# Layer 0's attention with four output banks in two sets, and its side products and transfers in a new order

**Trace summary.** One profiled execution on the slowest core, in us unless ns is written; L12 is line 12 of the kernel. 1 busy time (PEld: TensorE's weight loads), 2 busy tenths in 40 slices (PEclk: granted clock), 3 DMA queues, 4 the chain that ended last, 5 costly groups with the idle time before them and its releaser, 6 DMA issues. The chain is left out here.

```text
span 5234.3 us, 68874 instructions; the slowest of 8 cores (5088.2 to 5234.3 us)
## 1 busy us (share of the span) xinstructions
PE 4066.5 (78%) x21906; PEld 1744.4 (33%) x22146; DVE 2364.8 (45%) x3711; ACT 2087.3 (40%) x2350; POOL 624.9 (12%) x690
## 2 busy tenths in 40 slices
PE   0777808888888778737956667666699999999999
PEld 0333303333333233313433113321244444444444
DVE  1444414545455555536685443745133333333332
ACT  0334407667666666621143433533222222222222
POOL 1000011111111211200033131322100000000000
PEclk9988958889988888868977558855799999999887
DMA  5555585565665655544722333224421101110100
GB/s 110 121 140 140 155 152 174 168 206 185 197 200 170 204 196 163 190 149 147 213 100 66 79 91 115 88 57 105 136 78 39 39 31 39 39 39 31 39 22 27
DMA packets 383907, 607.29 MB, mean 116 GB/s; under 512 B 177416, under 2 KB 287624, under 8 KB 367688
## 3 DMA queue, kind: packets, MB, share of 16 engines
q1 hardware_dynamic: 362008, 473.88, 30.0%
q0 software_dynamic: 21552, 128.99, 8.6%
HBM read 418.29 MB, written 205.46 MB: 119 GB/s over the span
## 5 line engine op out<-in xcount | busy, mean ns | idle before, releaser
L847 ACT ACTIVATE b_ex<-b_sc 128x1024 bf16<-128x1024 f32 x1024 | 991.2, 1037 | 490.7 <-PE b_sc L745 247.2
L770 PE MATMUL b_oo<-b_ex,b_v 128*128 128x512 bf16 (+8 forms) x2401 | 659.8, 361 | 183.6 <-DVE b_ea L901 152.0
L1844 PE MATMUL g_pgu<-g_wg,g_xq 128*128 128x512 fp8e4 x2048 | 500.1, 388 | 23.5 <-DMA g_wu<-h_wu 19.5
L1844 PE MATMUL g_pgu<-g_wu,g_xq 128*128 128x512 fp8e4 x2048 | 499.6, 388 | 0.7 <-DVE g_gu L1945 0.7
L1945 DVE TENSOR_TENSOR g_gu<-g_pgu,g_sg 128x512 f32<-128x512 f32 x256 | 176.7, 691 | 676.2 <-PE g_pgu L1844 676.1
L1872 PE MATMUL g_pd<-g_wd,g_hT 128*128 128x512 fp8e4 x2048 | 467.0, 391 | 1.1 <-DVE g_hT L1923 1.1
L729 PE MATMUL b_sc<-b_q,b_k 64*128 64x512 bf16 (+3 forms) x2432 | 428.4, 370 | 33.7 <-DVE b_t L864 29.0
L1906 ACT ACTIVATE g_sg<-g_pgu,g_sga 128x512 f32<-128x512 f32 x256 | 175.8, 687 | 662.9 <-PE g_pgu L1844 662.9
L770 PEld LDWEIGHTS b_oo<-b_ex,b_v 128*128 128x128 bf16 x2528 | 169.1, 99 | 376.4 <-issue 354.5
L1872 PEld LDWEIGHTS g_pd<-g_wd,g_hT 128*128 128x128 bf16 x2048 | 204.9, 100 | 257.7 <-issue 61.8
L1844 PEld LDWEIGHTS g_pgu<-g_wu,g_xq 128*128 128x128 bf16 x2048 | 204.0, 100 | 254.6 <-issue 50.5
(11 more groups left out here) (203 smaller groups left out, 5534.6 us busy)
## 6 DMA issues: line engine op xcount, KB each, us to landing
b_wf<-wg POOLq DMA_DIRECT2D x32, 1024.0 KB, 8.7
b_wf<-wu POOLq DMA_DIRECT2D x32, 1024.0 KB, 8.6
b_wf<-wd POOLq DMA_DIRECT2D x32, 1024.0 KB, 8.3
h_v<-a_v SPq DMA_DIRECT2D x64, 384.0 KB, 4.5
b_v<-h_v SPq DMA_DIRECT2D x32, 768.0 KB, 9.3
h_t<-b_rsb SPq DMA_DIRECT2D x32, 768.0 KB, 5.7
b_t<-h_t SPq DMA_DIRECT2D x32, 768.0 KB, 8.4
f_lr<-h_uq SPq DMA_DIRECT2D x192, 128.0 KB
```

The lines of the kernel that those rows point to most:

```text
L770: ins = pe.matmul(o_[:, a:b], tab[:, ci * 192 + 64 * h:ci * 192 + 64 * h + 128], ex[u % NA][:, h * 512 + a:h * 512 + b], start=(ci == 0), ...
L847: a.activation(ex[u % NA][:], sc[u % 2][:], AT.Exp, scale=0.125).then_inc(ex_ok, 1)
L1844: ins = pe.matmul(pgu[bank][:], xqT[G % 2][:, k * 512 + r * 128:k * 512 + (r + 1) * 128], w_[:, k * INNER + c * 512:k * INNER + (c + 1) * ...
```

**Starting point.**

| | us |
|---|---|
| runs of the kernel before, median of 2 | 5270.5 (5191.17 and 5349.84) |
| the profiled execution, its own time | 5235.79 |
| its span on the slowest core (core 0) | 5234.3 |
| spans of all cores | 5088.2 to 5234.3 |
| busy on core 0: PE, DVE, ACT, POOL | 4066.5, 2364.8, 2087.3, 624.9 |
| the exponentials of this stage, first to last start | 785.3 to 2266.2 |

**Computes.**

```python
xn = layernorm(x)                                    # x: 16 x 2048 x 1024
q, k, v = proj(Wq, bq), proj(Wk, bk), proj(Wv, bv)   # b h s 64
idx = clip(pos[None, :] - pos[:, None], -20, 20) + 20
attn1 = einsum("bhqd,bhkd->bhqk", q, k)
attn2 = einsum("bhqd,qkd->bhqk", q, rel_k[idx])
attn = softmax((attn1 + attn2) / 8, axis=-1)
w1 = einsum("bhqk,bhkd->bhqd", attn, v)
w2 = einsum("bhqk,qkd->bhqd", attn, rel_v[idx])
s = (w1 + w2).transpose(0, 2, 1, 3).reshape(B, S, E) @ Wo.T + bo
```

**Modification.** The three rotating banks and the bank for side products become four banks in two sets of two. A query tile uses one set, and the side products use the set that the current tile leaves idle: `rel` the second set during tile 0, `flip` the first set during tile 1, `band` the first set during tile 3. Their units move accordingly. VectorE copies a tile's banks out at its third unit after the tile's end, behind the mask, in place of the first. The fills of the position table are split over two stretches of units, the weight work is spread over the pair, the queries are loaded on their own ahead of keys and values, and the queue of transfers is put in another order. `b_of` gets a second buffer. The diff is cut to its core; the rest renames banks and semaphores to match.

```diff
     NA = 4
-    FLIP_AT, REL_AT, BAND_AT = (20, 22), (24, 26, 28, 30), (38, 40, 42, 44)
-    INV_AT, FAR_AT, FILL_AT = 14, 33, 46
+    REL_AT, FLIP_AT, BAND_AT = (8, 9, 11, 12), (26, 28), (50, 52, 54, 56)
+    EV_AT, INV_AT, FAR_AT = 2, 23, 14
+    FILL_AT = [k for k in range(31, 39) for _ in range(2)] + [k for k in range(45, 53) for _ in range(2)]
...
         sc = [pr.psum(ps, f"b_sc{i}", [128, 1024]) for i in range(2)]
-        oo = [pr.psum(ps, f"b_oo{i}", [128, 512]) for i in range(3)]
-        rp = pr.psum(ps, "b_rp", [128, 512])
-        rpb = rp[:].bitcast(BF16)
+        oo = [pr.psum(ps, f"b_oo{i}", [128, 512]) for i in range(4)]
+        relb, flipb, bandb = oo[2:4], [b[:].bitcast(BF16) for b in oo[0:2]], oo[0:2]
...
-        SUM_AT = (6, 8, 10, 12, 17, 35)
-        TERN_AT = (5, 6, 7, 8, 9, 10, 11, 12, 13, 15, 17, 18, 25, 27, 29, 34, 35, 36)
-        FREE_AT = (7, 9, 11, 13, 18, 36), (8, 11, 14, 19, 30, 37)
+        SUM_AT = (6, 16, 27, 37, 47, 58)
+        TERN_AT = (7, 10, 13, 16, 17, 18, 25, 27, 29, 33, 36, 38, 45, 46, 47, 53, 55, 58)
+        FREE_AT = (9, 19, 30, 40, 50, 61), (15, 20, 31, 40, 49, 60)
         z_ok, cast_ok = pr.sem("b_zero"), pr.sem("b_cast")
-        qk_ld, v_ld = pr.sems("b_qkld", 2), pr.sems("b_vld", 2)
+        q_ld, qk_ld, v_ld = pr.sems("b_qld", 2), pr.sems("b_qkld", 2), pr.sems("b_vld", 2)
...
             def sp_prog(s):
+                def load_q(P):
+                    i, sq, p = P % 2, P // NPAIR, P % NPAIR
+                    if P >= 2:
+                        s.wait_ge(qk_ok, NU * (P - 1))
+                    s.dma_start(out=qq[i][:], in_=d["h_q"].ap()[sq, p]).then_inc(q_ld[i], 16)
+
                 def load(P):
                     i, sq, p = P % 2, P // NPAIR, P % NPAIR
                     if P >= 2:
                         s.wait_ge(av_ok, NU * (P - 1))
-                    s.dma_start(out=qq[i][:], in_=d["h_q"].ap()[sq, p]).then_inc(qk_ld[i], 16)
...
+
+                def sums_in(P):
                     s.wait_ge(z_wr, 32 * (P + 1))
                     if P >= 1:
                         s.wait_ge(zr_ok, P)
...
                 s.wait_ge(z_ok, 1)
+                load_q(0)
                 load(0)
                 skew_out(0)
                 skew_in(0)
                 for P in range(NP + 1):
+                    if P + 1 < NP:
+                        load_q(P + 1)
                     if P >= 1:
                         strips(P - 1, 3)
                         sums(P - 1)
-                    if P + 1 < NP:
-                        load(P + 1)
-                    if P >= 1:
                         diag(P - 1)
-                        inverse(P - 1)
                     if P < NP:
                         strips(P, 0)
-                    if P >= 1:
-                        shift_out(P - 1)
                     if P + 1 < NP:
                         skew_out(P + 1)
                     if P >= 1:
-                        shift_in(P - 1)
+                        sums_in(P - 1)
                     if P + 1 < NP:
                         skew_in(P + 1)
+                        load(P + 1)
+                    if P >= 1:
+                        inverse(P - 1)
                     if P < NP:
                         strips(P, 1)
                     if P >= 1:
-                        store(P - 1)
+                        shift_out(P - 1)
+                        shift_in(P - 1)
                     if P < NP:
                         strips(P, 2)
+                    if P >= 1:
+                        store(P - 1)
...
                     for h, dv in ((0, t["dva"]), (1, t["dvb"])):
-                        n = 2 * (u // 16) + h
-                        o_ = oo[n % 3]
-                        if ci == 0 and n >= 3:
-                            pe.wait_ge(ev_ok, n - 2)
+                        tile = u // 16
+                        o_ = oo[2 * (tile % 2) + h]
+                        if ci == 0 and h == 0:
+                            if tile >= 2:
+                                pe.wait_ge(ev_ok, 2 * (tile - 1))
+                            if qt == 1:
+                                pe.wait_ge(r_ev, 4 * min(P + 2, NP))
+                            if qt == 2 and P >= 1:
+                                pe.wait_ge(at_ev, 2 * P)
+                            if qt == 0 and P >= 2:
+                                pe.wait_ge(fin_ok, 4 * (P - 1))
...
                     if n == 0:
-                        pe.wait_ge(qk_ld[i], 48 * (P // 2 + 1))
+                        pe.wait_ge(q_ld[i], 16 * (P // 2 + 1))
                         if P >= 2:
-                            pe.wait_ge(at_ev, 2 * (P - 1))
-                    if 4 * P + n >= 1:
-                        pe.wait_ge(r_ev, 4 * P + n)
+                            pe.wait_ge(ev_ok, 8 * (P - 1))
+                    if n == 1 and P == 9:
+                        pe.wait_ge(tot_ev, 1)
+                    if n >= 2:
+                        pe.wait_ge(r_ev, 4 * P + n - 1)
...
                 def flip(P, n):
-                    pe.wait_ge(a_ld, 32 * (P + 1))
-                    if P == 7:
-                        pe.wait_ge(tot_ev, 1)
-                    pe.wait_ge(r_ev, 4 * min(P + 2, NP))
-                    if P >= 1:
-                        pe.wait_ge(fin_ok, 4 * P)
-                    if 2 * P + n >= 1:
-                        pe.wait_ge(at_ev, 2 * P + n)
+                    if n == 0:
+                        pe.wait_ge(a_ld, 32 * (P + 1))
+                        pe.wait_ge(ev_ok, min(8 * (P + 1) + 2, 8 * NP))
...
                 def band(P, qt):
                     if qt == 0:
                         pe.wait_ge(at_ld, 32 * (P + 1))
-                        pe.wait_ge(r_ev, 4 * min(P + 3, NP))
-                    if 4 * P + qt >= 1:
-                        pe.wait_ge(fin_ok, 4 * P + qt)
-                    pe.matmul(rp[:], t["rvd"][:], abs_[:, qt * 512:(qt + 1) * 512], start=True,
+                        pe.wait_ge(ev_ok, min(8 * (P + 1) + 6, 8 * NP))
+                        pe.wait_ge(at_ev, 2 * (P + 1))
+                    if qt >= 2:
+                        pe.wait_ge(fin_ok, 4 * P + qt - 1)
+                    pe.matmul(bandb[qt % 2][:], t["rvd"][:], abs_[:, qt * 512:(qt + 1) * 512], start=True,
                               stop=True).then_inc(bd_ok, 1)
...
+                    if P == 8 and v == 6:
+                        pe.wait_ge(z_ok, 1)
+                        pe.wait_ge(ws_ok, NW)
+                        pe.wait_ge(ev_ok, 8 * P)
+                        pe.matmul(relb[1][:, 0:NW], ones[:], wacc[:], start=True, stop=True).then_inc(tot_ok, 1)
                     if P + 1 < NP and v in REL_AT:
                         rel(P + 1, REL_AT.index(v))
-                    if P == 8 and v == 2:
-                        pe.wait_ge(z_ok, 1)
-                        pe.wait_ge(ws_ok, NW)
-                        pe.wait_ge(fin_ok, 28)
-                        pe.matmul(rp[:, 0:NW], ones[:], wacc[:], start=True, stop=True).then_inc(tot_ok, 1)
                     if P >= 1 and v in FLIP_AT:
                         flip(P - 1, FLIP_AT.index(v))
                     if P >= 1 and v in BAND_AT:
...
                     cols = slice(qt * 512, (qt + 1) * 512)
                     v.wait_ge(av_ok, 16 * (tile + 1))
-                    v.tensor_copy(ea[P % 2][:, cols], oo[2 * tile % 3][:]).then_inc(ev_ok, 1)
-                    v.tensor_copy(eb[P % 2][:, cols], oo[(2 * tile + 1) % 3][:]).then_inc(ev_ok, 1)
+                    v.tensor_copy(ea[P % 2][:, cols], oo[2 * (tile % 2)][:]).then_inc(ev_ok, 1)
+                    v.tensor_copy(eb[P % 2][:, cols], oo[2 * (tile % 2) + 1][:]).then_inc(ev_ok, 1)
...
                 for u in range(N + NU):
                     P, k = u // NU, u % NU
-                    if u % 16 == 0 and 16 <= u <= N:
-                        evac(u // 16 - 1)
                     if u < N and MSK[k] is not None:
                         mask(u)
+                    if u % 16 == EV_AT and 16 <= u <= N + EV_AT:
+                        evac(u // 16 - 1)
                     if P < 8 and k in SUM_AT:
                         magnitude(6 * P + SUM_AT.index(k))
-                    if P == 8 and k == 4:
+                    if P == 8 and k == 6:
                         scales()
...
                         if k == FAR_AT:
                             far(P + 1)
-                        if FILL_AT <= k < FILL_AT + 16:
-                            fill(P + 1, 2 * (k - FILL_AT))
-                            fill(P + 1, 2 * (k - FILL_AT) + 1)
+                        for n in range(32):
+                            if FILL_AT[n] == k:
+                                fill(P + 1, n)
                     if P >= 1:
                         if k == INV_AT:
                             inverse(P - 1)
```

(55 more changed lines are left out.)

**Estimate beforehand.** TensorE was taken to set the attention stage's pace, its 246 us of waits all on the path. 137 + 55 + 15 + 35 - 25 = 217 us off about 5215 gave 5000 us, range 4920 to 5110.

**After the run.** Run time went down by 1.3%.

| | before | after |
|---|---|---|
| median of the runs, us | 5220.9 (10 runs) | 5164.21 (12 runs) |
| range of the runs | 5191.17 to 5349.84 | 5076.71 to 5240.3 |
| profiled execution, its own time | 5235.79 | 5187.07 |
| span on the slowest core (core 0) | 5234.3 | 5185.6 |
| first to last start of the exponentials, core 0 | 785.3 to 2266.2 | 772.1 to 2094.8 |

The ratio is 0.9869, with a 95% interval of 0.9805 to 0.9933: 1.3% faster, where 5000 us (4.2% under 5220.9) had been forecast. Every ratio here compares only executions in which neither half of the chip was slowed at a lower granted clock, while the medians are of all executions.

What follows compares the result with a forecast made beforehand.

Steps and rivals of the forecast that it cites:

- The banks: Attention stage, TensorE at a new query tile: two sets of two banks take off 137 of 152 us of waits.
- The shifted band: Attention stage, band product waiting for shifted rows: sent before the store, band at unit 50 not 38, saves 55 of 64.8 us.
- The masks: Attention stage, TensorE's waits for VectorE's masks (16.3 + 16.1 us): weight sums spaced by ten units save 15 us.
- The clock: Attention stage, TensorE's granted clock: rises from 0.87 to 0.91, shrinking 1128 us of work by about 45 us; 35 counted.
- the 25 us of other new waits: Attention stage: about 25 us lost as side products hold banks the next tiles need and ScalarE comes nearer the limit.
- The rest of the program is not touched: Everything outside the attention stage: claimed untouched, with no term in the sum.
- The risk named: Attention stage: band chain or skewed table misses its slot every pair, VectorE holds bank sets; 20 us per pair, about 5300 us.

**Why the prediction missed: the stage gave two thirds of the forecast, and an untouched stage took a share back.**

**Outcome.** 5000 us was forecast, in a range of 4920 to 5110, and 5164.21 was measured, 1.3% faster (ratio 0.9869, interval 0.9805 to 0.9933). The main cause of the gain is that the output banks no longer stop TensorE at a change of query tile: 152.0 us of waits went to none, and the stage shrank from 1472.0 to 1323.5 us on the mean of the cores. The main cause of its small size is that one or more pairs of cores lost about 110 us again in layer 1's linear attention, which the change doesn't touch. Two steps of the prediction failed: the shifted band, whose wait was to shrink by 55 us and grew by 60, and the rest of the program, which was put at nothing and grew by 122.7 us on core 0. From a forecast gain of 217 us to the 48.7 us that core 0's span fell by in the profiled executions, 168.3 are missing: 58.8 in the stage and 122.7 behind it, less 13.2 by which the stage began earlier.

**The banks: right.** 137 of 152 us were to go, and all 152 went. It took the four banks: spreading VectorE's weight work alone, with three, made the kernel 1.4% slower and left 115.3 us of that wait. What the later copying out adds to the fourth bank was not tried by itself. The spreading is needed beside four banks: with the weight sizes of the first eight pairs back at their old units the stage was 37.2 us longer, with a new wait of 35.4 us on core 0 for relative scores still in the idle set, and a clock of 0.89 in place of 0.95 in the first half.

**The shifted band: wrong in sign.** 55 of 64.8 us were to go, since the band now has until unit 50. The wait rose to 124.9 us. The prediction looked at what the band's own transfers no longer stood behind (the skewed write and the store) and not at what the new order puts ahead of them. The keys and values, 2.5 MB, are now issued just before the write of the inverse sums, and that 16 KB write lands after 17.8 us in place of 2.1; the queue stood still for it 254.2 us in 15 pairs in place of 37.9, and the band's transfers stand behind it. With nothing but the keys and values moved behind the band, the wait was 12.5 us, the stage 1214.5 us and the kernel 3.6% faster than before.

**The masks: too high.** 15 us were to go; the waits for masks on core 0 went from 32.4 to 29.1. The spaced weight sums were to do it, and had no part in it: with the sums bunched again in the changed kernel these waits were 29.2 us.

**The clock: right in kind, too low.** 35 us were counted, and the working gave about 45 for a rise from 0.87 to 0.91, where 1128 us times 0.87/0.91 give 50. PE's busy time in the stage, for the same work, fell from 1219.19 to 1156.29 us with the granted clock from 0.88 to 0.93, thus 62.9 us (1219.19 times 0.88/0.93 is 1154); with the band's wait gone too it was 1138.35 at 0.97. A clock of 0.50 had followed a wait of 9.6 us before the change. The Trainium skill, "TensorE: Matmul & The Clock Gate", section "HAM oscillation — how this bites in real kernels", tells of such a course, in which the engine's waits between bursts of products put the clock down each time; this trace agrees, with 0.50 in the 6 us behind that wait and 0.95 in the 15 us that follow.

**The sum of the stage.** On core 0: -152.0 (banks), +60.1 (band), -3.3 (masks) and -62.9 (clock) make -158.1, and the stage shrank by 158.2 us. (The last of the band's 15 waits, 12.5 us before and 12.8 after, lies behind the stage in both, which leaves the difference as it is.) Against the forecast of -217, the band is 115 us worse and the masks 12, while the banks are 15 us better, the clock 28, and the 25 us of other new waits did not come. In the stage, the step that failed is the band's.

**"The rest of the program is not touched": true of the code, wrong of the time.** On core 0 everything behind the stage grew by 122.7 us, about 100 of them in the linear attention and 18 behind it. Of the executions after the change, the profiled one shows this loss on cores 0 to 3, and two more, by their spans, on one pair of cores each, which ended at 5117.0 and 5126.0 us beside 4958.8 to 5015.1 for the other six, and at 5133.4 and 5137.9 beside 4971.9 to 5042.7. In five profiled executions with the full transfers there, two neighbouring cores (0 and 1, 2 and 3, ...) that came to it within 10 us of each other took 874 to 918 us for it (8 pairs), and those 12.3 us or more apart 777 to 803 (12 pairs). Of the four pairs of the kernel before, with bank waits of 115.2 to 159.7 us from core to core, none was that close; after the change two were. How often either kernel brings a pair so close is not known, as the starts were read in one execution of each. With seven eighths of the query copies left out, the changed kernel's eight cores ended within 43 us of each other, and it was 171.4 us ahead of the kernel before so thinned (4949.95 and 5121.37 us, profiled executions). That shows that the gain of the stage reaches the end where no pair loses, but not what the copies do, since there no pair began within 12 us. With the keys and values moved as well, one pair began 3.1 us apart with the thin copies and lost at most 15 us. So the loss goes with the step of the two cores (20 pairs), and by this one pair it needs the copies too. That the step causes it was not tried, as no run set a pair's distance on purpose, and what the two contend for stays open.

**The risk named** was that transfers miss their slots in every pair. The band's did: its product waited 8 us a pair in place of 4, which took back 60 us and not the whole gain. VectorE held up no bank set: no wait for an output bank was left.

**What to carry to other kernels.**

Before moving a small transfer that others wait for, list what is issued just ahead of it in the new order, with its size: here a 16 KB write behind 2.5 MB of loads took the band's wait from 64.8 to 124.9 us, though the band was due 12 units later. A bank lent to side work is free only once that work is copied out, so the copies out must be placed together with it. On several cores, a gain counts only if the slowest core keeps it: compare the spans of all cores stage by stage, and look in untouched stages for cores that now arrive together.

**What the runs showed of the hardware.**

- Two neighbouring cores in step in a stage of many loads of 128 KB moved 83 and 81 GB/s (cores 0 and 1) where two out of step moved 101 each (cores 4 and 5), at the same busy share of their DMA engines (0.37 and 0.38). Pairs that started 12.3 us or more apart escaped it for the 780 us of the stage.
- A 16 KB write landed after 2.1 us at the median before the change, after 17.8 us with 2.5 MB of loads issued just ahead of it, and after 5.9 us with these loads moved behind it.
- In the linear attention TensorE was granted 0.50 (1.2 GHz) while PE was busy 109.64 of 160 us, and in the attention of layer 0, at its fullest, 0.97 with PE busy 1138.35 of 1213 us.
